# Linear attention: half-array products paired by sequence, and the queries' exponential taken per head from PSUM

## What was changed

Four things change in `stage_linear`; no other stage is touched.

- The key context and the output products of the two sequences are issued in turn, each pair into the two halves of the array's columns (output partitions 0 to 63 and 64 to 127). The mixing products become sixteen of 64 rows and 64 outputs, in place of eight of 64 rows and 128 outputs, and their second PSUM target is the bank of the key context.
- VectorE takes the negated maximum of each head only; ScalarE takes the exponential straight from PSUM, one instruction per head with the maximum as bias, eight for a unit of 512 columns. The PSUM buffer is free after that.
- The context is loaded twice, into both halves of the partitions, so that its rounding is one ScalarE instruction, and the remainder moves from VectorE to GpSimd. Both are done a tile earlier.
- The order of the slots around these is new (positions of `output`, `positions_out`, `back`, `mix`, `mixing`, `biased`).

```diff
@@ sync: loads
             def load(t, u):
-                sp.dma_start(cx[:, u, :], ins["ctx"][:, t, :]).then_inc(s[f"ctx_in{u}"], 16)
-                sp.dma_start(cxt[:, u, :, :], ins["ctxT"][:, t, :, :]).then_inc(s[f"ctx_in{u}"], 16)
+                for half in range(2):
+                    sp.dma_start(cx[S * half:S * half + S, u, :, :],
+                                 ins["ctx"][:, t, :].rearrange("(b c) d -> c b d", b=2)).then_inc(s[f"ctx_in{u}"], 16)
+
+            def load_transposed(t, u):
+                sp.dma_start(cxt[:, u, :, :], ins["ctxT"][:, t, :, :]).then_inc(s[f"cxt_in{u}"], 16)
@@ gpsimd
+            def context_rest(t, u):
+                pool.wait_ge(s["cs_hi"], t + 1)
+                nc.gpsimd.tensor_tensor(cs[S:P, :, :], cx[S:P, u, :, :], cs[S:P, :, :].bitcast(F32), ALU.subtract)\
+                    .then_inc(s["cs_lo"], 1)
+                pool.wait_ge(s["cs_lo"], t + 1)
...
             def pair(t, u):
-                A(t + 1, 1 - u, None if isinstance(t, int) else t - 1)
+                norm(t + 1, 1 - u)
+                if later(t):
+                    channel_norm(t - 1)
+                for i in range(UN):
+                    queries(t + 1, 1 - u, i)
+                    if i == 5 and context_after(t):
+                        pool.wait_ge(s["q"], (t + 1) * UN + i + 1)
+                        context_rest(t + 2, u)
@@ vector
-            def context_rest(t, u):
-                for b in range(2):
-                    dve.wait_ge(s["cs_hi"], t * 2 + b + 1)
-                    nc.vector.tensor_tensor(cs[other(b), b, :], cx[own(b), u, :], cs[own(b), b, :].bitcast(F32),
-                                            ALU.subtract).then_inc(s["cs_lo"], 1)
...
-            def query_shift(t, u, i):
+            def query_max(t, u, i):
                 dve.wait_ge(s["lg"], at("lg", t * 2 * UN + UN + i + 1))
                 heads = queries_ps(i)[:, :].rearrange("p (h d) -> p h d", h=H0)
-                nc.vector.reduce_max(qmax[:, u, i, :], heads, AX.X).then_inc(s["qmax"], 1)
-                dve.wait_ge(s["qmax"], t * UN + i + 1)
-                nc.vector.tensor_tensor(q[:, u, i, :].rearrange("p (h d) -> p h d", h=H0), heads,
-                                        qmax[:, u, i, :].unsqueeze(2).to_broadcast([P, H0, DH0]), ALU.subtract)\
-                    .then_inc(s["qsub"], 1)
+                nc.vector.reduce_max(qmax[:, u, i, :], heads, AX.X, negate=True).then_inc(s["qmax"], 1)
@@ scalar
             def query_exp(t, u, i):
-                act.wait_ge(s["qsub"], at("qsub", t * UN + i + 1))
-                nc.scalar.activation(q[:, u, i, :], q[:, u, i, :], ACT.Exp).then_inc(s["qexp"], 1)
+                act.wait_ge(s["qmax"], t * UN + i + 1)
+                for h in range(H0):
+                    ex = nc.scalar.activation(q[:, u, i, DH0 * h:DH0 * h + DH0], queries_ps(i)[:, DH0 * h:DH0 * h + DH0],
+                                              ACT.Exp, bias=qmax[:, u, i, h:h + 1])
+                ex.then_inc(s["qexp"], 1)
...
-            def kc_out(t, b):
-                act.wait_ge(s["kc"], t * 2 + b + 1)
-                nc.scalar.copy(kc[:, b, :], kc_ps[0:S, :]).then_inc(s["kcev"], 1)
+            def kc_out(t):
+                act.wait_ge(s["kc"], t * 2 + 2)
+                nc.scalar.copy(kc[:, :], kc_ps[:, :]).then_inc(s["kcev"], 1)
@@ tensor
-                mm = nc.tensor.matmul(kc_ps[0:S, :], cxt[:, u, r, S * b:S * b + S], kT[:, KC * b + r, :],
-                                      start=r == 0, stop=r == KC - 1)
...
+            def key_context(t, u, r):
+
+                pe.wait_ge(s["ktev"], at("ktev", t * UN + KC + r + 1))
+                if r == 0:
+                    pe.wait_ge(s[f"cxt_in{u}"], (t - u) * 8 + 16)
+                    pe.wait_ge(s["mtev"], at("mtev", t * 2))
+                for b in range(2):
+                    mm = nc.tensor.matmul(kc_ps[own(b), :], cxt[:, u, r, S * b:S * b + S], kT[:, KC * b + r, :],
+                                          start=r == 0, stop=r == KC - 1)
+                    if r == KC - 1:
+                        mm.then_inc(s["kc"], 1)
+
+            def mix(t):
+
+                c.wait_alone("pe", pe, s["kcev"], at("kcev", t + 1))
+                for r in range(KC):
+                    for b, mixed in enumerate((mt_ps, kc_ps)):
+                        for side in range(2):
+                            h = 2 * r + side
+                            mm = nc.tensor.matmul(mixed[own(side), S * r:S * r + S], kc[own(b), S * h:S * h + S],
+                                                  G[own(b), h, :], start=True, stop=True)
+                            if r == KC - 1:
+                                mm.then_inc(s["mt"], 1)
+
+            def output(t, r):
+
+                if r == 0:
+                    pe.wait_ge(s["mtev"], at("mtev", t * 2 + 2))
+                    pe.wait_ge(s["added"], at("added", t))
+                pe.wait_ge(s["qdev"], at("qdev", t * UN + KC + r + 1))
+                for b in range(2):
+                    mm = nc.tensor.matmul(out_ps[own(b), :], M[:, KC * b + r, :], qT[:, KC * b + r, :],
+                                          start=r == 0, stop=r == KC - 1)
+                    if r == KC - 1:
+                        mm.then_inc(s["out"], 1)
...
@@ tensor: pair, what joins the transposes and logits of slot i
-                    if not isinstance(t, int):
-                        if i < KC:
-                            output(t - 1, 1, i)
-                        if i == 6:
-                            positions_out(t - 1)
-                        if i == UN + 2:
-                            back(t - 1)
-                    if KC <= i < KC + UN:
-                        key_context_part(t, u, (i - KC) // KC, i % KC)
-                    if i == UN + 1:
-                        mix(t, 0)
-                    if i == UN + 5:
-                        mix(t, 1)
-                    if i >= 2 * UN - KC:
-                        output(t, 0, i - 2 * UN + KC)
+                    if i < 2 and later(t):
+                        output(t - 1, 2 + i)
+                    if i == 4 and later(t):
+                        positions_out(t - 1)
+                    if i == 10 and later(t):
+                        back(t - 1)
+                    if 6 <= i < 6 + KC:
+                        key_context(t, u, i - 6)
+                    if i == 11:
+                        mix(t)
+                    if i >= 14:
+                        output(t, i - 14)
@@ scalar: pair
-                context_rounded(t + 1, 1 - u)
                 for i in range(UN):
                     keys_out(t, i)
                     key_exp(t + 1, 1 - u, i)
                     if i == 1:
                         normed_rounded(t + 1)
-                    if i == 4 and not isinstance(t, int):
+                    if i == 2 and later(t):
                         biased(t - 1)
-                kc_out(t, 0)
-                query_exp(t + 1, 1 - u, 0)
                 for i in range(UN):
-                    if i < UN - 1:
-                        query_exp(t + 1, 1 - u, i + 1)
                     queries_out(t, i)
-                    if i == 3:
-                        kc_out(t, 1)
+                    query_exp(t + 1, 1 - u, i)
+                    if i == 1:
+                        kc_out(t)
+                    if i == 5 and context_after(t):
+                        context_rounded(t + 2, u)
```

More of the change, by code:

```diff
@@ L55, in __init__ @@
         self.v = {n: nc.dram_tensor(f"v{n}_scratch", (P, KVH, TILES, HD), F32).ap() for n in (2, 3)}
-        self.held = {x: nc_(nc.semaphore(f"held_{x}")) for x in ("act", "dve", "pool")}
+        self.held = {x: nc_(nc.semaphore(f"held_{x}")) for x in ("act", "dve", "pool", "pe")}
     def wait_alone(self, name, eng, sem, count):
@@ L2213, in stage_linear @@
     nc, ins = c.nc, c.ins
-    s = c.names("lin", "x0 x1 x2 x3 w_in w_hi w_lo gmm g ctx_in0 ctx_in1 cs_hi cs_lo stats mean_var veps rstd xln xs_hi xs_lo "
-                       "lg kmax kexp qmax qsub qexp qsum "
+    s = c.names("lin", "x0 x1 x2 x3 w_in w_hi w_lo gmm g ctx_in0 ctx_in1 cxt_in0 cxt_in1 cs_hi cs_lo stats mean_var veps rstd xln xs_hi xs_lo "
+                       "lg kmax kexp qmax qexp qsum "
                        "qrcp q krow tk ktev kc kcev mt mtev tq qdev out y ytr csum cmean dev sq vsum veps2 rstd2 z ztr added")
@@ L2225, in stage_linear @@
         wv, wo = sb("wv", [DH0, H0, S]), sb("wo", [DH0, H0, S])
-        G = sb("G", [S, H0, S])
+        G = sb("G", [P, H0, S])
         bout, gain = sb("bout", [P, 1]), sb("gain", [P, 1])
-        cx, cxt = sb("ctx", [P, 2, D]), sb("cxt", [P, 2, KC, P])
+        cx, cxt = sb("ctx", [P, 2, 2, D]), sb("cxt", [P, 2, KC, P])
         st, mv = sb("st", [P, 2, 6]), sb("mv", [P, 2, 2])
@@ L2238, in stage_linear @@
         qT = sb("qT", [P, UN, D])
-        kc = sb("kc", [S, 2, HW])
+        kc = sb("kc", [P, HW])
         M = sb("M", [P, UN, S])
@@ L2248, in stage_linear @@
```

(136 more changed lines are left out.)

9 lines of the change are left out of this document (1 added, 8 removed).

## What the kernel has to compute

```python
# HEADS = 8, DIM_HEAD = 64; B = 32, c = 64 positions, n = 512
q = jnp.einsum('oc,bcn->bon', Wq, x)
kv = jnp.einsum('oc,bcn->bon', Wkv, context)
k, v = jnp.split(kv, 2, axis=1)
q = jax.nn.softmax(split_heads(q), axis=-2) * scale
k = jax.nn.softmax(split_heads(k), axis=-1)
v = split_heads(v)
ctx = jnp.einsum('bhdn,bhen->bhde', k, v)
out = jnp.einsum('bhde,bhdn->bhen', ctx, q)
out = jnp.einsum('oc,bcn->bon', Wout, out) + b_out[None, :, None]
mean = jnp.mean(out, axis=1, keepdims=True)
var = jnp.var(out, axis=1, keepdims=True)
x = x + (out - mean) * jax.lax.rsqrt(var + 1e-05) * g
```

## The kernel as it stood

| what | value |
|---|---|
| median of the runs | 3610.7 us |
| profiled execution, its time / its span | 3607.88 us / 3606.2 us |
| busy share of the span: PE, DVE, ACT, POOL | 91%, 56%, 37%, 30% |
| 600 to 660 us: PE, DVE, ACT, POOL busy of 60.00 us | 56.59, 46.66, 38.51, 16.66 |
| 660 to 720 us: the same | 56.03, 50.92, 33.31, 23.75 |
| 840 to 900 us: the same | 57.56, 47.17, 36.88, 18.62 |
| granted TensorE clock in those stretches | 1.00 |

### One profiled run, no edit

One profiled execution on the slowest core, in us unless ns is written; L12 is line 12 of the kernel. 1 busy time (PEld: TensorE's weight loads), 2 busy tenths in 40 slices (PEclk: granted clock), 3 DMA queues, 4 the chain that ended last, 5 costly groups with the idle time before them and its releaser, 6 DMA issues. The chain is left out here.

```text
span 3606.2 us, 50524 instructions
## 1 busy us (share of the span) xinstructions
PE 3277.2 (91%) x16384; PEld 2518.7 (70%) x16384; DVE 2003.5 (56%) x3345; ACT 1333.6 (37%) x3580; POOL 1083.4 (30%) x1002
## 2 busy tenths in 40 slices
PE   5999879999986786999999999968799999999977
PEld 4888634444444655888888888856588888888866
DVE  6344378878873645555555555554544444444445
ACT  2222155565552313444444444422233333333333
POOL 1233223323330023333333333313522222222214
PEclk9999989999998897999999999999899999999998
DMA  4333310000000201111111111000211111111101
GB/s 142 99 98 95 114 58 12 17 12 12 17 6 6 94 15 45 51 39 50 39 50 39 50 39 50 24 9 0 68 39 49 38 50 52 43 49 38 40 21 47
DMA packets 168841, 163.57 MB, mean 45 GB/s; under 512 B 10608, under 2 KB 142320, under 8 KB 162208
## 3 DMA queue, kind: packets, MB, share of 16 engines
q1 hardware_dynamic: 168736, 162.13, 14.5%
HBM read 123.30 MB, written 38.80 MB: 45 GB/s over the span
## 5 line engine op out<-in xcount | busy, mean ns | idle before, releaser
L836 DVE TENSOR_TENSOR X<-X,at_ps_wo 128x512 f32<-128x512 f32 x128 | 88.0, 688 | 373.4 <-PE at_ps_wo L700 373.4
L1340 DVE TENSOR_TENSOR at_q_tok<-at_ps_q,at_rr 128x512 f32<-128x512 f32 x128 | 88.2, 689 | 316.2 <-POOL at_rr L1100 316.2
L598 POOL TENSOR_TENSOR at_prob<-at_prob,at_rc 128x1024 f32<-128x1024 f32 x32 | 61.0, 1906 | 604.9 <-DVE at_rc L865 604.9
L342 PE MATMUL kv_bank<-kv_w_hi,kv_ct_hi 128*128 128x512 f32 x512 | 207.8, 406 | 24.6 <-DVE kv_w_lo L260 24.6
L1247 ACT ACTIVATE at_q_tok<-at_ps_q 128x128 f32<-128x128 f32 x512 | 134.9, 278 | 245.0 <-PE at_ps_q L1143 245.0
L700 PE MATMUL at_ps_wo<-at_wo_hi,at_ot_hi 128*128 128x512 f32 x512 | 213.9, 418 | 11.3 <-DVE at_ot_lo L824 11.2
L1196 PE MATMUL at_ps_wo<-at_wo_hi,at_ot_hi 128*128 128x512 f32 x512 | 212.5, 415 | 12.2 <-DVE at_ot_lo L1324 12.2
L1143 PE MATMUL at_ps_q<-at_wq_hi,at_xt_hi 128*128 128x512 f32 x512 | 217.1, 424 | 6.5 <-POOL at_wq_lo L1084 3.9
L644 PE MATMUL at_ps_q<-at_xt_hi,at_wq_hi 128*128 128x512 f32 x512 | 213.3, 417 | 5.8 <-DVE at_xt_lo L884 5.8
L342 PE MATMUL kv_bank<-kv_w_lo,kv_ct_hi 128*128 128x512 f32 x512 | 204.4, 399 | 0.0
L342 PE MATMUL kv_bank<-kv_w_hi,kv_ct_lo 128*128 128x512 f32 x512 | 204.2, 399 | 0.0
(11 more groups left out here) (334 smaller groups left out, 8736.9 us busy)
## 6 DMA issues: line engine op xcount, KB each, us to landing
at_v_raw<-v_scratch SPq DMA_DIRECT2D x256, 128.0 KB, 3.0
v_scratch<-kv_vsb SPq DMA_DIRECT2D x32, 512.0 KB, 3.6
kT_scratch<-kv_kts SPq DMA_DIRECT2D x32, 512.0 KB, 4.1
at_wq_raw<-wq_dram SPq DMA_DIRECT2D x16, 1024.0 KB, 4.9
at_k<-kT_scratch SPq DMA_DIRECT2D x64, 256.0 KB, 2.6
at_wo_raw<-wo_dram SPq DMA_DIRECT2D x16, 1024.0 KB, 5.3
kv_kts<-wkv_dram SPq DMA_DIRECT2D x4, 1024.0 KB, 6.2
kv_ct<-ctxT_dram SPq DMA_DIRECT2D x16, 256.0 KB, 4.4
```

Of the source, the lines that this page charges most:

```text
L342: mm = nc.tensor.matmul(bank[BANK_OF[i]][:, :], a[:, u, k, :], b[:, k, HALF * i:HALF * i + HALF], start=k == 0 and j == 0, stop=k == KC - ...
L598: nc.gpsimd.tensor_tensor(half, half, over_keys(rc[:, :]), ALU.mult).then_inc(s["prob"], 1)
L836: nc.vector.tensor_tensor(tile, tile, wo_ps[:, :], ALU.add).then_inc(s["xacc"], 1)
L1340: nc.vector.tensor_tensor(q_tok[:, t % 2, :, :], q_ps[t % 2][:, :, :], rr[:, t % 2, :].unsqueeze(2).to_broadcast([P, GROUP, HD]), ALU.mult)\
```

## Measured

Faster: a run takes 2.7% less time than it did.

The changed kernel takes 3516.06 us (median of 4 runs, 3513.53 to 3519.27) against 3611.97 us for the kernel before in the same runs: ratio 0.9732, 95% interval 0.9714 to 0.975, so 96 us less. The profiled execution of the changed kernel took 3513.53 us, with a span of 3511.7 us.

A forecast was written before the change was run, and what follows sets the result against it. TensorE was taken to bound the linear-attention stage; with paired products a tile of about 39 us falls to 31 to 33 us, 6.5 us each over 15 tiles, about 98 us, giving 3512 us, range 3480 to 3600.

The forecast's parts named there:

- The main cause that it named: Linear-attention stage: two sequences' products issued back to back into opposite array halves run side by side, taking 8 us per tile off TensorE.
- TensorE bounds the stage and needs 28 to 29 us per tile once the halves overlap: Linear-attention loop: TensorE, busy 56 to 58 of 60 us, loses 8 us per tile and then needs 28 to 29.
- VectorE falls to about 25 us per tile: Linear-attention loop: VectorE, about 32 us per tile, loses eight subtractions of 0.69 us and the context's remainder.
- ScalarE pays at most 9 us and then has 28 to 32 us: Query exponentials: eight pieces of about 0.2 us replace one of 0.63 us; ScalarE had 21 to 25 us per tile.
- The tile takes 31 to 33 us, set by TensorE, ScalarE and their hand-overs: Linear-attention loop: a tile of about 39 us falls to 31 to 33 us, set by both engines and hand-overs.
- 6.5 us per tile over 15 tiles, 98 us: Linear-attention loop: total saving, 6.5 us for each of 15 tiles, about 98 us.
- Nothing outside these rounds: Whole kernel: the saving was counted over 15 tiles only, in a stage read as roughly 480 to 1080 us.
- The wait at the tile's head should shrink too: TensorE's wait for the context's remainder, 0.91 us, should shrink; no size given for the saving.
- The way to end slower: halves that don't overlap, and query buffers that wait for the longer exponentials: TensorE keeps 16 us, mixing adds about 1 us per tile, buffers wait: about 3625 us; slower had chance 0.08.
- Without overlap: Halves do not run side by side: about 3625 us with query-buffer waits, near 3590 us with the waits gone.

## Review

### Why the prediction was right

The prediction was 3512 us and the time is 3516 us. The main cause that it named is the one that the runs show: the two sequences' products of 64 outputs, issued in turn into opposite halves of the array's columns, run side by side. Two of them hold TensorE for 1.08 us where one held it for 1.07 us. With the products of one sequence issued next to each other again, and nothing else changed, two take 1.93 us and the kernel takes 3587.2 us, 71 us more, out of 96 us gained; with VectorE subtracting as before the same step is 87 us (3516.9 to 3603.5 us). The Trainium skill, page "TensorEngine Tiling (Array Packing)", section "Key Properties", says that different tiles can execute their weight loads and matmuls in parallel; the trace agrees, with 1.08 us against 1.93.

Point by point:

- *TensorE bounds the stage and needs 28 to 29 us per tile once the halves overlap.* Right. In the changed kernel it is busy for 308 of 360 us, which is 28.4 us of a tile of 33.2.
- *VectorE falls to about 25 us per tile.* Nearly: 253 of 360 us, 23.4 us of a tile. What the estimate left out is that the scaling of the mixing matrix, now on 128 partitions in place of 64, fell from 26.4 to 13.4 us over the sixteen tiles, 0.8 us a tile.
- *ScalarE pays at most 9 us and then has 28 to 32 us.* Right in the number: 323.6 of 360 us, 29.9 us of a tile, 7.0 us more than the 22.9 before. Its own terms, 21 to 25 us and 8.6 us more, add up to 30 to 34 us and not to 28 to 32. A piece of 64 columns costs 0.2 us, eight of them 1.59 us. The Trainium skill, page "ScalarE: Activation LUTs", section "What ACT_TABLE_LOAD costs", gives 280 ns and 0.833 ns per column with a pointer bias, less 93 ns of overlap between neighbours; an estimate from it is 0.24 us a piece and 1.9 us for eight. The measurement, 0.2 and 1.59, decides.
- *The tile takes 31 to 33 us, set by TensorE, ScalarE and their hand-overs.* Just above its upper edge, 33.2 us in the loop (33.05 with the shorter spacing ahead of it). That ScalarE is one of the two limits is shown: with one exponential per unit in place of eight (other heads' maxima left out) the tile is 29.26 us and the kernel 3457.6 us.
- *6.5 us per tile over 15 tiles, 98 us.* This term was too large: the fifteen rounds of the loop gave 82 us. Fourteen of them went from 38.5 to 33.2 us each, 74.2 us, where the prediction had 39 and, by its 6.5 us, 32.5. The last round, up to the first transposes behind the loop, went from 48.8 to 40.6 us, 8.2 us. So 0.5 us of the error per tile is the old tile, from a count of 61 exponentials in 300 us, and 0.7 us the new one.
- *Nothing outside these rounds.* 12 us came from there. The stage had been read as ending near 1080 us of the span and ends near 1115. Behind the loop, up to the next stage, 44.4 us became 38.5: the last tile's eight output products took 5.42 us and take 3.65, and its context products take 3.65 us together where each sequence's four took 3.65. Another 3.1 us lie ahead of the loop and 3.1 us in the later stages, whose code is the same; why those are shorter is open. The sum is 82.4 + 5.9 + 3.1 + 3.1 = 94.5 us. That the forecast lies only 4 us off is in part luck, as a saving per tile that was too large stands against a tail that was left out.
- *The wait at the tile's head should shrink too.* Said without a size. It took 8.8 us in 360 before, 0.9 us a tile, and between 600 and 960 us the changed kernel has no such wait. What its removal gave by itself is not shown. In the new kernel it must not come back: with rounding and remainder, now on GpSimd, put at the tile's head, TensorE idled up to 4.3 us there, came back at a granted clock of 0.50, and the kernel took 3562.6 us, 46 us more.
- *The way to end slower: halves that don't overlap, and query buffers that wait for the longer exponentials.* The first did not happen. The second did: TensorE waits for them 21 us in 360, but the time stayed well below the old one. Without overlap the prediction had 3625 us, or 3590 with the waits gone; with the products of one sequence next to each other again and the wait at the head gone, the kernel took 3587 us.

What the prediction did not see is that moving the subtraction to ScalarE gives almost nothing once the products are paired: with the subtraction back on VectorE the kernel takes 3516.9 us, which can't be told from 3516.1. It is worth 16 us only while the products are unpaired. The early context alone was not run on the kernel before; what the runs give is that all of the change but the pairing and the exponential (early context, quarter products, new order) yields 6 us (3603.5 against 3609.6 us).

### What to carry to other kernels

Products that fill half of the array's columns should be issued in turn into the two halves, not in a row into one: at equal instruction count this was worth 71 to 87 us of 3600 here. Ask in the same breath who takes over: after the pairing ScalarE's or VectorE's work on the query logits set the tile, and shifting it between them changed nothing, while taking it away (one exponential for eight) gave 58 us. Take a tile's length from the spacing, within the loop, of an instruction that occurs once per tile, not from a count in a window, and size the tail behind the loop separately.

### What the runs showed of the hardware

The record of one 64-column exponential lasts 544 ns on average in the changed kernel, yet eight of them pass in 1.59 us; a 128-column activation in another stage has 278 ns. Where ScalarE was never idle its records overlapped and grew: a copy of 512 columns is recorded with 0.59 us behind a wait and with up to 1.03 us behind the exponentials, though the next instruction started 0.46 us after it. The start-to-start time, not the mean duration, is the price of an instruction there.

The mixing products, sixteen of 64 rows and 64 outputs in the four quarters of the array, ran as 32 instructions within 0.70 us (606.75 to 607.45 us), where the two groups of 64 rows and 128 outputs had taken 1.16 us each.

Products in opposite halves overlapped in part even when they were not issued in turn. At the end of the stage the kernel before issued four output products into one half and directly behind them four into the other; the eight took 5.42 us, where four into one half took 3.65 us, and where eight issued in turn take 3.65 us.

TensorE's clock fell after waits. In the kernel with the late context the granted clock was 1.00 up to 634 us and 0.50, the lower level of 1.2 GHz, from 634.5 to 637 us, after a wait of 4.29 us; the matmuls there took 0.63 us each, and 0.39 to 0.40 us at 1.00. In the changed kernel it was 0.50 from 648 to 651 us, after three waits of 0.96, 0.95 and 1.19 us, and a pair of output products took 1.83 us in place of 1.08. The changed kernel had 1.00 granted in three of the six stretches of 60 us from 600 to 960 us, 0.97 in two and 0.91 in one, though waits of about 1 us stand in every tile, so not each of them brought a fall. The kernel before had 1.00 in all six, and the one with a single exponential 1.00 in all five from 600 to 900 us.
